# Moving tokens to the experts' slots and back: dispatch-matrix products replaced by indirect transfers through device memory

### What is the reference?

```python
h = relu(x @ rW1 + rb1); h = relu(h @ rW2 + rb2)
scales = softmax(h @ rW3 + rb3)                       # 8 experts
topk_scales, topk_experts = top_k(scales, 2)
e_flat = topk_experts.reshape(B, T * 2)
pos = (exclusive count of earlier tokens that chose the same expert)
keep = pos < capacity                                 # 80 slots an expert
dispatched = zeros((E, B, capacity, C)).at[e_flat, b_idx, pos_c].set(where(keep, x_rep, 0), mode='drop')
hh = relu(dispatched @ eW1 + eb1)                     # 128 -> 512
eout = hh @ eW2 + eb2                                 # 512 -> 128
gathered = where(keep, eout[e_flat, b_idx, pos_c], 0).reshape(B, T, 2, C)
out = sum(topk_scales[..., None] * gathered, axis=2)
x = x + 0.5 * out
```

### What was edited?

For each sequence and mixture, the matrices and the three uses of TensorE on them (product to the slots, 20 transposes, product back to the tokens) are gone, and so is the step that multiplied them by the gates. Instead VectorE works out a row number for each token and choice; GpSimd issues eight indirect transfers (four tiles, two choices) that write each token's row of 128 channels and 8 gates to its slot in device memory; SyncE fetches the 640 slots back in one plain transfer; TensorE transposes them in chunks of 128 (ten for a pair, in three steps). After the experts the outputs are transposed as before, multiplied by their slot's gate on VectorE, and written to device memory in one plain transfer; eight indirect transfers with an accumulating add bring them to the residual. A token that found no slot is sent out of bounds and reads a row of zeros. The plan is laid anew: router steps of the second sequence run beside the first one's sends, and the prologue also holds the second sequence's router of the next pair. SyncE now goes through its side steps before the transfer of the max rows, which it issues in the last tick of a head and no longer in the first. The diff, cut to its core:

```diff
--- before.py
+++ after.py
+ROW = C + E
+NOWHERE = 8192.0
...
+        dest = [sb(f"dest{s}", [P, NT, E]) for s in range(PAIR)]
+        row_no = [sb(f"row_no{s}", [P, TOPK, NT]) for s in range(PAIR)]
+        to_row = [sb(f"to_row{s}", [P, TOPK, NT], U32) for s in range(PAIR)]
+        from_row = [[sb(f"from_row{s}_{i}", [P, TOPK, NT], U32) for i in range(2)] for s in range(PAIR)]
+        gate_of = sb("gate_of", [P, SC, E])
+        slot_gate = sb("slot_gate", [P, PAIR, SC])
+        sent = [nc.dram_tensor(f"sent{s}", [SLOTS_B, ROW], F32).ap() for s in range(PAIR)]
+        results = [nc.dram_tensor(f"results{s}", [SLOTS_B + 1, C], F32).ap() for s in range(PAIR)]
...
         def dispatch(m, s):
-            return ([("matrix", m, s, 0), ("matrix", m, s, 1), NEXT, ("matrix", m, s, 2), ("matrix", m, s, 3), ("disp", m, s),
-                     ("weight", m, s, 0), ("weight", m, s, 1), ("weight", m, s, 2), NEXT, ("weight", m, s, 3), NEXT])
-
-        def turned(m, s):
-            return [("dt", m, s, c) for c in range(SC)]
+            sends = []
+            for k in range(TOPK):
+                sends += [("send", m, s, k, 0), ("send", m, s, k, 1), NEXT, ("send", m, s, k, 2), ("send", m, s, k, 3), NEXT]
+            return sends + [NEXT, ("fetch", m, s), NEXT]
+
+        def arrived(m):
+            return [NEXT] + [("xd", m, j) for j in range(PAIR + 1)]
...
-        def combine(m, s):
-            return [("comb", m, s), NEXT]
+        def gathers(m, s, k):
+            return [("gather", m, s, k, 0), ("gather", m, s, k, 1), NEXT, ("gather", m, s, k, 2), ("gather", m, s, k, 3), NEXT]
+
+        def combine_one(m, s):
+            return [("put", m, s), NEXT, NEXT] + gathers(m, s, 0) + gathers(m, s, 1) + [NEXT, ("joined", m, s)]
+
+        def combine(m):
+            return ([("put", m, 0), ("put", m, 1), NEXT, NEXT] + gathers(m, 0, 0) + gathers(m, 1, 0) + gathers(m, 0, 1)
+                    + [("joined", m, 0)] + gathers(m, 1, 1) + [NEXT, ("joined", m, 1)])
...
-        prologue = (interleave(experts_norm(0, 0) + router(0, 0), experts_norm(0, 1) + router(0, 1))
-                    + interleave(dispatch(0, 0) + turned(0, 0), dispatch(0, 1)) + interleave(turned(0, 1), experts_norm(1, 0))
-                    + experts(0) + combine(0, 0) + interleave(prepare(0), router(1, 0)[:NC + 2])
-                    + to_logits(1, 0)[NC + 2:] + combine(0, 1) + from_logits(1, 0) + [("rep", 0, 1)])
+        prologue = (experts_norm(0, 0) + router(0, 0)
+                    + interleave(dispatch(0, 0), experts_norm(0, 1) + router(0, 1))
+                    + interleave(dispatch(0, 1), experts_norm(1, 0) + router(1, 0)) + arrived(0)
+                    + experts(0) + interleave(combine_one(0, 0), experts_norm(1, 1) + router(1, 1)) + prepare(0)
+                    + combine_one(0, 1) + [("rep", 0, 1)])
         MARGIN = 6
         assert NH * 2 - LEAD - MARGIN >= NH - UNIT + TAKE_AT
         lay(FIRST + 4, FIRST + 4 + 4, prepare(1))
         lay(FIRST, needed(2) - MARGIN - 1,
-            dispatch(1, 0) + interleave(experts_norm(1, 1), turned(1, 0)) + router(1, 1)
-            + dispatch(1, 1) + turned(1, 1) + experts(1) + combine(1, 0) + combine(1, 1))
+            dispatch(1, 0) + dispatch(1, 1) + arrived(1) + experts(1) + combine(1))
...
-            return (experts_norm(m, 0) + router(m, 0) + dispatch(m, 0) + interleave(experts_norm(m, 1), turned(m, 0))
-                    + router(m, 1) + dispatch(m, 1) + turned(m, 1) + experts(m))
+            return (experts_norm(m, 0) + router(m, 0) + interleave(dispatch(m, 0), experts_norm(m, 1) + router(m, 1))
+                    + dispatch(m, 1) + arrived(m) + experts(m) + combine(m))
...
+                def fetch(m, s):
+                    sp.wait_ge(sends[s], SENDS * (m + 1))
+                    if m:
+                        sp.wait_ge(*full("xd", m - 1, PAIR))
+                        sp.wait_ge(gate_sb[s], m)
+                    sp.dma_start(slots[s][:, :, :], sent[s].rearrange("(c p) n -> p c n", p=P)).then_inc(fetched[s], 16)
+
+                def put(m, s):
+                    sp.wait_ge(*took("eo", m, s))
+                    sp.wait_ge(*took("eo", m, PAIR))
+                    if m:
+                        sp.wait_ge(joins[s], SENDS * m)
+                    sp.dma_start(results[s][0:SLOTS_B, :].rearrange("(c p) n -> p c n", p=P), eo[s][:, :, :]).then_inc(puts[s], 16)
...
-                def weight(m, s, t):
-                    if t % 2:
-                        return
-                    pool.wait_ge(disp_sb[s], NT * m + t + 1)
-                    if t < NT - 1:
-                        pool.wait_ge(disp_mm[s], (NT - 1) * m + t + 1)
-                    else:
-                        pool.wait_ge(*full("disp", m, s, 1))
-                    d = disp_of(m, s)[:, t, :].rearrange("p (e k) -> p e k", e=E)
-                    pool.tensor_tensor(d, d, gate[s][:, t, :].unsqueeze(2).broadcast_to([P, E, CAP]),
-                                       ALU.mult).then_inc(weighted[s], 1)
+                def send(m, s, k, t):
+                    if k == 0 and t == 0:
+                        pool.wait_ge(rows_in[s], m + 1)
+                        if m:
+                            pool.wait_ge(fetched[s], 16 * m)
+                    pool.indirect_dma_start(out=sent[s], out_offset=bass.IndirectOffsetOnAxis(ap=to_row[s][:, k, t:t + 1], axis=0),
+                                            in_=xn_gate[s][:, t, :], in_offset=None, bounds_check=SLOTS_B - 1,
+                                            oob_is_err=False).then_inc(sends[s], 16)
+
+                def gather(m, s, k, t):
+                    if t == 0:
+                        if k == 0:
+                            pool.wait_ge(puts[s], 16 * (m + 1))
+                        else:
+                            pool.wait_ge(joins[s], SENDS * m + 16 * NT)
+                    i = PAIR * EXPERTS_PAIR[m] + s
+                    pool.indirect_dma_start(out=xs[i][:, t, :], out_offset=None, in_=results[s],
+                                            in_offset=bass.IndirectOffsetOnAxis(ap=from_row[s][m % 2][:, k, t:t + 1], axis=0),
+                                            compute_op=ALU.add).then_inc(joins[s], 16)
...
+                def slots_turned(m, j):
+                    b = room("xd", m, j)
+                    if j < PAIR:
+                        copy_step(xd[:, j, 0:BANK], bank(b), "xd", m, j)
+                    else:
+                        copy_step(xd[:, :, BANK:SLOTS_B], bank(b, 0, PAIR * P).rearrange("c (s k) -> c s k", s=PAIR), "xd", m, j)
...
+                    if d < PAIR and l - 1 in EXPERTS_LN:
+                        dve.wait_ge(sends[d], SENDS * (EXPERTS_LN.index(l - 1) + 1))
...
-                    link(dve.scalar_tensor_tensor(keep[s][:, :, :], pos, float(CAP), chosen[s][:, :, :], ALU.is_lt, ALU.mult))
-                    dve.scalar_tensor_tensor(place[s][:, :, :], pos, 1.0, keep[s][:, :, :], ALU.add,
-                                             ALU.mult).then_inc(taken[nth["pos", m, s] % 2], 1)
-                    link(dve.scalar_tensor_tensor(gate[s][:, :, :], gate[s][:, :, :], 0.5, keep[s][:, :, :], ALU.mult, ALU.mult))
-
-                def matrix(m, s, t):
-                    dve.tensor_tensor(disp_of(m, s)[:, t, :].rearrange("p (e k) -> p e k", e=E),
-                                      slot_no[:, :].unsqueeze(1).broadcast_to([P, E, CAP]),
-                                      place[s][:, t, :].unsqueeze(2).broadcast_to([P, E, CAP]),
-                                      ALU.is_equal).then_inc(disp_sb[s], 1)
-
-                def weight(m, s, t):
-                    if t % 2 == 0:
+                    link(dve.tensor_scalar(over[s][:, :, :], pos, float(CAP), NOWHERE, ALU.is_ge, ALU.mult))
+                    dve.tensor_tensor(dest[s][:, :, :], over[s][:, :, :], pos, ALU.add).then_inc(taken[nth["pos", m, s] % 2], 1)
+                    dve.wait_ge(*took("pos", m, s))
+                    link(dve.tensor_tensor(sel[s][:, :, :, :], sel[s][:, :, :, :],
+                                           dest[s][:, :, :].unsqueeze(1).broadcast_to([P, TOPK, NT, E]), ALU.mult))
+                    link(dve.tensor_reduce(row_no[s][:, :, :], sel[s][:, :, :, :], AX.X, ALU.add))
+                    link(dve.scalar_tensor_tensor(to_row[s][:, :, :], topf[s][:, :, 0:TOPK].rearrange("p t k -> p k t"), float(CAP),
+                                                  row_no[s][:, :, :], ALU.mult, ALU.add))
+                    dve.tensor_scalar(from_row[s][m % 2][:, :, :], to_row[s][:, :, :], float(SLOTS_B), None,
+                                      ALU.min).then_inc(rows_in[s], 1)
+
+                def slot_gates(m, s):
+
+                    if s == PAIR:
                         return
-                    if t < NT - 1:
-                        dve.wait_ge(disp_mm[s], (NT - 1) * m + t + 1)
+                    dve.wait_ge(fetched[s], 16 * (m + 1))
```

(105 more changed lines are left out.)

78 lines of the change are left out of this document (28 added, 50 removed).

### What did one profiled run look like?

One profiled execution on the slowest core, in us unless ns is written; L12 is line 12 of the kernel. 1 busy time (PEld: TensorE's weight loads), 2 busy tenths in 40 slices (PEclk: granted clock), 3 DMA queues, 4 the chain that ended last, 5 costly groups with the idle time before them and its releaser, 6 DMA issues.

```text
span 1697.8 us, 26362 instructions
## 1 busy us (share of the span) xinstructions
PE 1446.3 (85%) x8776; PEld 845.5 (50%) x8776; DVE 974.5 (57%) x3623; ACT 749.8 (44%) x1555; POOL 480.5 (28%) x1187
## 2 busy tenths in 40 slices
PE   2988789988998988888899989889889889878685
PEld 1365457444654465444564457444654447544333
DVE  6041566565664566654665465855666655678682
ACT  1232245543543544543444444534445435446454
POOL 1011132332332232332332232422323322244331
PEclk9999889988999989989899989899899999979888
DMA  6002010100202011110102002020101101021200
GB/s 198 1 1 73 12 39 30 48 30 1 76 2 75 2 39 38 44 34 1 62 16 65 12 2 75 4 73 2 47 30 44 33 1 56 22 69 43 67 14 14
DMA packets 34316, 63.31 MB, mean 37 GB/s; under 512 B 4307, under 2 KB 26886, under 8 KB 29574
## 3 DMA queue, kind: packets, MB, share of 16 engines
q1 hardware_dynamic: 30902, 56.11, 10.8%
q10 hardware_dynamic: 3280, 5.52, 1.0%
HBM read 46.15 MB, written 14.68 MB: 36 GB/s over the span
## 4 chain that ended last, share of the span: by engine, by line
PE 67%; DVE 17%; issue 5%; DMA 3%; ACT 2%; POOL 2%; SPq 1%; POOLq 0%; ACTq 0%; DVEq 0%
PE ps L1112 60%; DVE ps L1078 5%; PE ps L1194 3%; DVE xn L933 2%; PE ps L1124 2%; DMA krep<-k_out 2%; PE ps L1322 1%; DVE stats L920 1%; POOL dispt L728 1%; DVE dispt L1042 1%; PE ps L1311 1%; DMA k_out<-kparts 1%; DVE mv L923 1%; DVE qmax L1078 1%; ACT prob L866 1%
## 5 line engine op out<-in xcount | busy, mean ns | idle before, releaser
L1078 DVE CUSTOM_DVE_ANT_0 ps<-ps,mask 128x512 f32<-128x512 f32 (+3 forms) x1024 | 489.2, 509 | 350.3 <-PE ps L1112 347.0
L866 ACT ACTIVATE prob<-ps 128x384 f32<-128x384 f32 (+1 forms) x768 | 392.7, 525 | 377.5 <-PE ps L1112 372.9
L758 POOL TENSOR_SCALAR_AFFINE_SELECT prob<-prob 128x128 f32<-128x128 f32 (+1 forms) x768 | 271.2, 357 | 870.2 <-ACT prob L866 866.1
L1112 PE MATMUL ps<-krep,qrep 96*128 96x512 bf16 (+3 forms) x1024 | 282.1, 318 | 68.8 <-DVE qmax L1078 49.8
L1112 PE MATMUL ps<-qrep,krep 99*128 99x512 bf16 (+3 forms) x1024 | 279.9, 315 | 3.6 <-ACT prob L866 3.1
L1112 PEld LDWEIGHTS ps<-krep,qrep 96*128 96x128 bf16 x1024 | 98.6, 101 | 296.6 <-DVE qmax L1078 142.7
L1112 PE MATMUL ps<-dispt,rw_sb 128*128 128x512 f32 x480 | 216.5, 594 | 0.3
L1112 PE MATMUL ps<-prob,vaug 128*9 128x512 f32 (+3 forms) x2048 | 183.5, 455 | 0.0
L1078 DVE DVE_READ_ACCUMULATOR2_ANT qmax<- 128x1 f32 x1024 | 144.7, 141 | 0.0
L1112 PEld LDWEIGHTS ps<-dispt,rw_sb 128*128 128x128 f32 x480 | 88.8, 190 | 96.4 <-issue 91.1
L793 ACT ACTIVATE work<-ps,bias 128x512 f32<-128x512 f32 x60 | 41.2, 687 | 161.1 <-PE ps L1112 161.1
(11 more groups left out here) (171 smaller groups left out, 1818.0 us busy)
## 6 DMA issues: line engine op xcount, KB each, us to landing
qrep<-q_out SPq DMA_DIRECT2D x96, 192.0 KB
krep<-k_out SPq DMA_DIRECT2D x96, 192.0 KB
q_out<-qparts SPq DMA_DIRECT2D x16, 384.0 KB, 2.6
k_out<-kparts SPq DMA_DIRECT2D x16, 384.0 KB, 3.3
ew_sb<-L_ffn_eW ACTq DMA_DIRECT2D x1, 2048.0 KB, 12.5
x<-L_attn_x SPq DMA_DIRECT2D x8, 256.0 KB, 5.2
out<-x SPq DMA_DIRECT2D x8, 256.0 KB, 2.3
rw_sb<-L_ffn_rW ACTq DMA_DIRECT2D x1, 1024.0 KB, 5.8
```

The source lines that it names most:

```text
L758: pool.affine_select(out=v, in_=v, compare_op=ALU.is_ge, fill=0.0, base=0, pattern=blocks_of + [[1, P]], channel_multiplier=-1).then_inc(c ...
L866: act.activation(prob[:, k % PRING, PROB_AT[b]:PROB_TO[b]], bank(B0 + score_bank(k, b), 0, width(b)), ACT.Exp).then_inc(ex, 1)
L1078: ins = dve.tensor_tensor_reduce(out=v, in0=v, in1=mask[:, T - size:T], scale=1.0, scalar=LOWEST, op0=ALU.add, op1=ALU.max, accum_out=qmax ...
L1112: return pe.matmul(o, left, right, start=start, stop=stop, skip_group_check=True)
```

### What were the times without the change?

| | before |
|---|---|
| median time, three runs | 1701.92 us |
| the profiled execution: its time, its span | 1699.56 us, 1697.8 us |
| PE (TensorE matmul) busy | 1446.3 us (85%) |
| DVE (VectorE) busy | 974.5 us (57%) |
| ACT (ScalarE) busy | 749.8 us (44%) |
| POOL (GpSimd) busy | 480.5 us (28%) |
| chain that ended last, by engine | PE 67%; DVE 17%; issue 5%; DMA 3%; ACT 2%; POOL 2% |
| mean DMA rate | 37 GB/s |

### What happened to the run time?

The kernel now needs 6.8% more time.

The change makes the kernel slower: 1816.66 us (1816.36 to 1820.24) against 1701.52 us, a ratio of 1.068 with a 95% interval of 1.066 to 1.070. The profiled execution has a span of 1814.9 us.

What follows compares the result with a forecast made beforehand. TensorE, busy 1446.3 of 1697.8 us, was taken to bound the kernel between attention ticks; 1702 - 221 (its work) - 73 (waits) + 72 (bursts, latencies, clock) = 1480 us, range 1405 to 1590 us.

Steps and rivals of the forecast that it cites:

- The gain: TensorE's matrix products and transposes: 233 us removed, 12 us of slot transposes added, net 221 us busy and 73 us of waits.
- The 73 us of waits: TensorE's idle time just before the removed products and transposes, mostly for VectorE's and GpSimd's matrix work, expected to go.
- The price: GpSimd's queue: each of 256 indirect transfers estimated at about 1 us, against 353 ns for one masking step.
- The cost: GpSimd beside attention: bursts delay masks, but 870 us idle holds the total; bursts, latencies and clock 72 us, about 9 a pair.
- The clock: TensorE: a lower clock after new idle time, counted inside the 72 us with bursts and latencies, not priced alone.
- The prologue: Before attention: latencies of sends, fetch, put and gathers show uncovered, each like a plain store's 2.6 us; inside the 72 us.
- The other side: GpSimd held 3 us or more per transfer: 770 us of bursts, all 294 us lost, about 1740 us; slower 0.12.

### Why was the prediction wrong?

The forecast was 1480 us with 1405 to 1590 us, faster; measured were 1816.66 us, 6.8% slower.

- **The cause.** The gathers back to the tokens hold GpSimd's in-order queue: sixteen for each pair of sequences, at 1555 ns each and up to 0.30 us between two; with the few masks that get between them this is some 32 us in a row, beside eight heads of attention that need 30 us without them. These eight heads took 59 us. With the 128 gathers left out the kernel took 1581.18 us, so they cost 235 us; with the 128 sends left out as well it took 1512.47 us, another 69 us, and TensorE's wait for the fetched slots, 62.8 us after the change, was gone. Before the change the kernel took 1701.52 us: the rest of the change had brought 189 us, and the indirect transfers took 304 us.
- **The gain: 233 us of TensorE's work removed, 12 us added, and 73 us of waits gone with it.** Half right; this step missed too. With no indirect transfers at all TensorE's busy time fell by 188.5 us, not 221 us: the busy times of the groups overlap where one product begins while another ends, and adding them counted such time twice. All of TensorE's groups add up to 1863 us before and to 1635 us without indirect transfers, 228 us less, while the engine's own busy time fell by 188.5 us. The 80 transposes of slots took 18.6 us and not 12 us, and 7.5 us of products and transposes of matrices were not listed; both are small. The 73 us of waits did not come back as a sum: TensorE's time without work stayed at 251 us. Behind the first normalization of attention outputs it fell from 189 to 156 us, in the prologue, ahead of it, it rose from 62 to 96 us. Part of the wait for a matrix was replaced by waits for row maxima (49.8 us before, 64.3 us without indirect transfers) and for normalized tokens (26.6 and 42.4 us). The step put the gain at 294 us; 189 us were there, with plain stores, fetches and the new plan already paid from it.
- **The price: about 1 us of GpSimd's queue for each indirect transfer.** Right for a send (995 ns, and about 0.30 us before the next), wrong for a gather: the accumulating add makes it 1555 ns, against 957 ns for the same gather without add, and that alone was worth 70 us. The Trainium skill, page "Perfetto Trace Analysis", section "DMA Instruction — SWDGE (GPSIMD)", says that the recorded span ends when the last descriptor has been written and not when the data has moved; the trace agrees, with 1555 ns of span against a median of 3.9 us to landing.
- **The cost: GpSimd idles for 870 us before its masks, so it holds the total but not each burst; bursts, latencies and clock were put at 72 us, 9 us for each pair.** This is the step that failed. The direction was seen, the size was four times too small: 304 us. An average hid it. GpSimd is busy for 41% of the span after the change, and in the first group of heads beside the gathers for 32.2 of 41.0 us. The 9 us a pair were not worked out from the stretch where the gathers stand; even with gathers of 957 ns (the kernel without the add) the two groups of heads beside them took 31.8 and 17.0 us, against 12.5 and 17.2 us without gathers, so the 1 us of the forecast would already have cost 19 us a pair there. What a pair lost is the full time that the gathers hold the queue: 29.6 us lost for 16 x 1.80 = 28.9 us held (1.555 us and a mean gap of 0.25 us), and 19.1 us lost for 16 x 1.21 = 19.3 us without the add. GpSimd's demand alone, these 28.9 us and 12.5 us of other work in a stretch that takes 29.7 us without gathers, would explain 11.7 us of it. The rest is time that the other engines lose behind the burst. With VectorE freed from its wait on the gathers the kernel still took 1780.3 us, and with one gather in a tick in place of two 1797.5 us: neither the wait nor the pairing alone holds much of it. How much the two hold together is not shown.
- **The clock.** The forecast had it inside the 72 us. TensorE's granted clock was 0.60 in the first group of heads beside gathers and 0.88 there without them, 0.848 and 0.905 over the whole; the same instructions took 35 us less of TensorE without gathers (busy time 1306.6 and 1271.5 us). The Trainium skill, page "TensorE: Matmul & The Clock Gate", Part 1, puts an idle array at 1.2 GHz, half of the full clock; the trace agrees, with a granted clock of 0.50 over 28 us of the prologue in which TensorE worked for 0.9 us. The lower clock came with the stall, since it rose when the gathers were left out; those 35 us of TensorE's time are about the most that it can have added to what the gathers cost.
- **The prologue.** Latencies without attention beside them were named and not priced. Attention's first outputs came 51 us later; leaving out the gathers gave 31 us of this back. Putting the two routers of the first pair side by side again gave nothing (1825.08 us). The other 20 us stay even without any indirect transfer (the outputs then come at 281.7 us, before the change at 262.4 us); the plain fetches and stores and the new order are left to hold them, and which of these does is not shown.
- **The other side.** The way named to a slower kernel, GpSimd in bursts that stop masks and attention, is the one that came about. It was priced at 3 us a transfer; 1.3 us for a send and 1.8 us for a gather, with the gap before it, were enough: the 304 us lost are more than the 294 us that were expected as gain, and far more than the 189 us that were there.

What stays open: why the add costs GpSimd 600 ns more, what one gather in a tick and VectorE freed from its wait give together, and whether gathers laid in ones beside router and expert steps, over 30 ticks or more, would be free.

### What carries over to other kernels?

Before work moves from the busiest engine to an idle one, take the receiving engine's demand in the very stretch where it lands: number of instructions times (held time + issue gap), plus what that queue does there anyway, against the length of the stretch without it. If it is more, the stretch grows at least by the excess (here 11.7 us), and where other engines wait behind the burst it can grow by the whole time that the new instructions hold the queue (here 29.6 us for 28.9 us held); another order or a freed waiter gave back 19 and 36 of 235 us. When removals are summed from groups of a pipelined engine, bound them by the engine's own busy total, and count waits as gained only if the next thing in line is ready; look at a prologue by itself.

### What was not expected of the hardware?

- An indirect gather of 128 rows of 512 bytes that adds onto its destination held GpSimd for 1555 ns, without the add for 957 ns, and a scatter of 128 rows of 544 bytes for 995 ns; between two of them lay 0.30 us, and 0.17 us after a mask.
